# Three sets of expert rows and slots in place of two in the route of a two-stage mixture-of-experts kernel

## The chip, the cores and the metric

The kernel runs on one core of a Trainium2 chip. The metric is the device time of one execution in microseconds (us), the median of several. In the text PE is TensorE, DVE is VectorE, ACT is ScalarE, POOL is GpSimd and SP is SyncE.

## What is computed

The input is x of shape 2 x 1024 x 128. Four residual blocks follow one another, each over a layer norm: gated slot attention, a mixture of experts (8 experts, each token to its best 2), a diagonal state-space block ("space" below), and the same mixture of experts again.

```python
x = x + attn_a(layernorm(x), Wq, Wk, Wv, Wf, g_norm_w, Wo)
x = x + ffn(layernorm(x), router_w, router_b, W1, b1, W2, b2)
x = x + attn_b(layernorm(x), log_Lam_real, Lam_imag, B, C, D, log_dt, W_out, b_out)
x = x + ffn(layernorm(x), router_w, router_b, W1, b1, W2, b2)

def ffn(x, ...):
    logits = x @ router_w + router_b
    topk_scores, topk_idx = top_k(logits, 2)
    gates = softmax(topk_scores)
    # each token's row goes to its two experts; sum of gate * (relu(x @ w1 + b1) @ w2 + b2)
```

## The kernel before, in words

The work is four stages in a row: attention (about 0 to 200 us), experts (to 298 us), space (to 411 us), experts again (to the end). Each engine's instructions are written out by hand, in one fixed order per engine, and semaphores tie the engines together. An engine never passes an instruction that waits.

**Pairs.** A stage before experts runs over 8 pairs of chunks (a chunk is 64 steps of both sequences, so 128 rows; a pair is 256 rows). `over_pairs` writes out the bodies 0 to 7. `n.n` is a pair's number in the stage, `n.k` its number over both stages (the space stage's pairs have k = 8 to 15), `n.par` is `n.n` modulo 2.

**The route** (class `Route`, shared by both stages) takes a finished pair of x and sends its rows to the experts. For the space stage the steps of one pair are:
- DVE takes mean and variance (`norm_stats` L522, `norm_moments` L531, `norm_ends` L538), ACT makes 1/std and the shift (`scalar_norm` L545 and L547, `scalar_shift` L455).
- ACT writes the normed rows into `rows[...]` (`scalar_normed`, L573, and the row ids, L577). The tile holds each row twice, once for each of its two experts. Before L573 stands the wait that this case is about: the scatters that last read this tile must have landed.
- PE transposes the rows (`tensor_transposed` L584), ACT copies them to `x_t` (L614), PE makes the router's logits (L594).
- DVE picks the two best experts (L649 to L683), ACT makes the exponential of the margin (`scalar_margin` L619), DVE writes the two gates into the same tile `rows` (`gate_total` L688, `gate_first` L695, `gate_second` L699).
- PE counts ranks (`tensor_ranks` L601 and L603), DVE adds them to the next free slots (`vector_ranks` L708 and L711), and `vector_slots` ends in `slots[...]` (L733).
- POOL issues four indirect DMAs (`gpsimd_scatter`, L739), which write the rows into `expert_inputs` in HBM at the slots.

**The space stage's order** (`space_and_route`). The route is spread over three bodies. Body n of the loop runs the space block for pair n, the norm, rows, transpose and logits of pair n-1, and the choice, ranks, slots and scatter of pair n-2; it also prepares the input of pair n+2. The orders inside body n:
- PE: transpose of the input of pair n+1 (L1803), `out_of_input` (L1782, L1785), `into` for pair n+1 (L1811, L1812), transposed rows of pair n-1 (L584), ranks of pair n-2 (L601, L603), `out_of_states` (L1791, L1795), logits of pair n-1 (L594).
- ACT: copy for pair n+1 (L1993), norm and rows of pair n-1 (L545 to L577), margin of pair n-2 (L619), `x_t` of pair n-1 (L614), input norm of pair n+2 (L1977 to L1986).
- DVE: x of pair n-1 (`end`, L1895), then the turns, scans and the route's small steps in turn up to L683, then L688 to L699, the ranks (L708), `input_ends` of pair n+2 (L1859), slots (L733).

After the loop come pairs 6 and 7: rows of pair 7, place of pair 6, choice and place of pair 7, and `vector_plan` (L759 to L788). SP may load expert rows (L1543) when the plan is there and all scatters have landed (`rows_there`).

`rows` and `slots` have two tiles each, taken by `n.par`:

```python
self.rows = [sb(f"rows{i}", 2, 2, ROW) for i in range(2)]
wait(act, self.scattered(n.par), n.k_half * 64)
```

So rows of pair p wait for the scatters of pair p-2. In the space stage the rows of pair n-1 stand in body n and those scatters are issued at the end of body n-1.

Of the kernel before, what the change touches and what calls it, by code (L numbers as in the profile page):

```python
# [44 lines left out]
LATE = 4 + 3 + 1 + E + 2 + 2  # L45
SU_WEIGHTS = 4
TABLE_STEPS = 1 + 2 * LEVELS + 1

# [36 lines left out]
def wait(eng, sem, count):  # L85

    if isinstance(count, int) and count <= 0:
        return
    eng.wait_ge(sem, count)
# [52 lines left out]
def semaphores(stage, nc, prefix, names):  # L142

    sems = [nc.alloc_semaphore(name=prefix + n) for n in names.split()]
    stage.sems.extend(sems)
    return sems
# [313 lines left out]
class Route:  # L460


    def __init__(self, ctx, nc, m, prefix):
        def sb(name, *free, dt=F32):
# [11 lines left out]
            semaphores(ctx, nc, prefix, "rank_ps place moved picked slot_f slots")  # L476
        self.s.scattered0, self.s.scattered1, self.s.plan = \
            semaphores(ctx, nc, prefix, "scattered0 scattered1 plan")
        self.s.marks, self.s.rstd_log, self.s.shift = semaphores(ctx, nc, prefix, "marks rstd_log shift")
        self.s.tails_at, self.s.tails_out, self.s.planned = \  # L480
            semaphores(ctx, nc, prefix, "tails_at tails_out planned")
        self.ln = Norm(sb, "ln")
        self.rows = [sb(f"rows{i}", 2, 2, ROW) for i in range(2)]
        self.x_t = sb("x_t", 2, P)
# [11 lines left out]
        self.slot_f = sb("slot_f", 4)  # L496
        self.slots = [sb(f"slots{i}", 4, dt=U32) for i in range(2)]
        self.count = sb("count", E)
# [9 lines left out]

    def scattered(self, par):
        return (self.s.scattered0, self.s.scattered1)[par]  # L510

# [37 lines left out]
    def vector_normed(self, dve, n):  # L549
        wait(dve, self.s.rstd, n.k + 1)  # L550
        wait(dve, self.scattered(n.par), n.k_half * 64)
        for u in range(2):
            self.nc.vector.tensor_scalar(self.rows[n.par][:, u, :, 0:D],
                                         chunk_rows(self.m, n, u).unsqueeze(1).to_broadcast([P, 2, D]),
                                         self.ln.mv[:, u, 0:1], self.ln.rstd[:, u:u + 1], ALU.subtract, ALU.mult)
        ids = self.m.c["ids"][:, bass.ds(n.n * 4, 4)].rearrange("p (u k) -> p u k", u=2)
        self.nc.vector.tensor_copy(self.rows[n.par][:, :, :, D], ids).then_inc(self.s.xn, 1)

# [8 lines left out]
    def scalar_normed(self, act, n):  # L567
        nc, s, ln = self.nc, self.s, self.ln
        wait(act, s.rstd, n.k + 1)
        scalar_shift(nc, act, ln, s.shift, n.n + 1)  # L570
        wait(act, self.scattered(n.par), n.k_half * 64)
        for u in range(2):
            nc.scalar.activation(self.rows[n.par][:, u, :, 0:D],  # L573
                                 chunk_rows(self.m, n, u).unsqueeze(1).to_broadcast([P, 2, D]),
                                 ACT.Identity, bias=ln.shift[:, u:u + 1], scale=ln.rstd[:, u:u + 1])
        ids = self.m.c["ids"][:, bass.ds(n.n * 4, 4)].rearrange("p (u k) -> p u k", u=2)
        nc.scalar.copy(self.rows[n.par][:, :, :, D], ids).then_inc(s.xn, 1)  # L577

    def tensor_transposed(self, pe, n):
        m, s = self.m, self.s  # L580
        wait(pe, s.xn, n.k + 1)
        to = self.x_bank(n)
        for u in range(2):
            mm = pe.transpose(to[:, P * u:P * u + P], self.rows[n.par][:, u, 0, 0:D], m.c["ident"])  # L584
        mm.then_inc(s.x_t_ps, 1)
# [104 lines left out]
    def gate(self, n, k):  # L690
        return self.rows[n.par][:, :, k, D + 1]

# [38 lines left out]
    def slots_out(self, dve, n):  # L731
        wait(dve, self.s.slot_f, n.k + 1)
        self.nc.vector.tensor_copy(self.slots[n.par][:], self.slot_f[:]).then_inc(self.s.slots, 1)  # L733

    def gpsimd_scatter(self, pool, n, rows_out):
        wait_apart(pool, self.s.slots, n.k + 1, self.ready)
        for u in range(2):
            for k in range(2):
                self.nc.gpsimd.indirect_dma_start(  # L739
                    rows_out[:, :], bass.IndirectOffsetOnAxis(ap=self.slots[n.par][:, 2 * u + k:2 * u + k + 1], axis=0),  # L740
                    self.rows[n.par][:, u, k, :], None).then_inc(self.scattered(n.par), 16)

    def rows_there(self, eng, last):

        for par in range(2):
            eng.wait_ge(self.scattered(par), 64 * (last.k + 1) // 2)
        eng.wait_ge(self.s.tails_out, 16 * E * (last.k + 1) // NPAIR)
# [980 lines left out]
def space_and_route(ctx, nc, m, dram, late, r, ex):  # L1728

    def sb(name, *free, dt=F32):  # L1730
# [14 lines left out]
    x_t = [sb(f"x_t{i}", 2, P) for i in range(2)]  # L1745
    in_cos = sb("in_cos", B, 2, C)
    free = [part[:, i * 2 * P:(i + 1) * 2 * P] for part in late.free_after_tables for i in range(4)]
    in_sin, back_cos, back_sin = ([buf.rearrange(form, **sizes) for buf, form, sizes in (
        (free[0], "s (b u t) -> s b u t", {"b": B, "u": 2}),
        (free[1], "s (u b t) -> s u b t", {"u": 2, "b": B}),  # L1750
        (free[2], "s (u b t) -> s u b t", {"u": 2, "b": B}))])
    turned, *state = [buf.rearrange("s (b t) -> s b t", b=B) for buf in free[3:6]]
    t_ps, in_ps, out_ps = m.bank[0], (m.bank[1], m.bank[3]), m.bank[2]
# [404 lines left out]
```

## Time and profile before

| what | us |
|---|---|
| median of 3 runs | 510.06 |
| lowest and highest of them | 507.22 and 510.45 |
| the profiled execution's own time | 509.09 |
| its span, first to last instruction | 507.2 |

The profiled execution is 0.97 us under the median, and 1.9 us of its time lie around its span. The mean granted clock of PE over it is 0.839 of full speed (2.4 GHz); in a stretch a granted clock of 1.00 is 2.4 GHz and 0.50 is 1.2 GHz. In the rows below, a timeline row is a run of like instructions of one engine: start, time from the first start to the last end, line, operation, output and input tiles, and in brackets the idle time of the engine ahead of it with what released it. The tiles' buffer numbers are left out there, so `ro_rows` stands for each of its tiles.

### The profile page before, as it was taken

To read this page: it belongs to the slowest core of one execution; us is meant where nothing else is said; L and a number is where in the kernel's file an instruction comes from. 1 tells how busy PE (TensorE), PEld (TensorE's weight loads), DVE (VectorE), ACT (ScalarE), POOL (GpSimd) and SP (SyncE) were. 2 spreads that over 40 slices of the span, in tenths; PEclk is the share of its full clock that TensorE was granted. 3 is DMA by queue.
4 is the path that set the end of the run, shared out by engine and by line. 5 is a ranking of instruction groups with operands and counts; after the bars stand their busy time and mean duration, and the time that the engine had idled before them with its cause. 6 is when DMAs were issued, how large, how long until landed. Compare 5 with 4: busy or idle time off the path is not lost.

```text
span 507.2 us, 12680 instructions
## 1 busy us (share of the span) xinstructions
PE 388.7 (77%) x3381; PEld 335.9 (66%) x3381; DVE 353.2 (70%) x1509; ACT 247.9 (49%) x696; POOL 181.5 (36%) x235
## 2 busy tenths in 40 slices
PE   0499899999999975189999937768763259999950
PEld 0287677787877854179999934556553249999940
DVE  3437888888888845648988945866653628889844
ACT  1447375484573722146777714544422037777720
POOL 4699400330311306305545530034443505455440
PEclk9979999999999977569999985765555569999985
DMA  7970000000000001212222223000100212222218
GB/s 162 292 173 2 1 1 2 22 23 2 24 12 13 22 1 37 68 50 63 74 63 73 62 82 110 2 22 21 33 27 28 78 39 70 63 77 68 68 38 241
DMA packets 41050, 29.30 MB, mean 58 GB/s; under 512 B 5936, under 2 KB 37456, under 8 KB 41008
## 3 DMA queue, kind: packets, MB, share of 16 engines
q1 hardware_dynamic: 30336, 16.66, 12.7%
q0 software_dynamic: 4544, 9.38, 5.5%
q10 hardware_dynamic: 6128, 2.76, 2.0%
q8 instruction: 19, 0.31, 0.3%
q14 instruction: 23, 0.19, 0.1%
HBM read 16.23 MB, written 12.55 MB: 57 GB/s over the span
## 4 chain that ended last, share of the span: by engine, by line
PE 62%; DVE 9%; issue 9%; DMA 8%; ACT 6%; POOL 4%; DVEq 0%; ACTq 0%; SPq 0%; POOLq 0%
PE banks L1587 14%; PE banks L1597 13%; POOL expert_inputs L739 4%; DMA expert_inputs<-ro_rows,ro_slots 4%; PE banks L977 3%; PE banks L893 3%; PE banks L969 2%; PE banks L1010 2%; PE banks L1020 2%; PE banks L1579 2%; PE banks L430 2%; DMA x_rows<-in_L_attn_a_x_dram 2%; DMA results<-expert_results 2%; PE banks L1000 2%; PE banks L929 2%
## 5 line engine op out<-in xcount | busy, mean ns | idle before, releaser
L739 POOL DMA_INDIRECT expert_inputs<-ro_rows,ro_slots x64 | 62.4, 976 | 200.4 <-DVE ro_slots L733 185.4
L1566 POOL DMA_INDIRECT expert_results<-ex_y,ex_to x78 | 75.5, 968 | 96.8 <-DVE ex_y L1643 85.9
L1587 PE MATMUL banks<-ex_x_t,ex_w_of_tile 128*128 128x128 f32 x624 | 86.3, 283 | 1.4 <-ACT ex_x_t L1674 1.4
L1597 PE MATMUL banks<-ex_w_of_tile,ex_h 128*128 128x128 f32 x624 | 83.5, 277 | 0.9 <-DVE ex_h L1624 0.9
L1587 PEld LDWEIGHTS banks<-ex_x_t,ex_w_of_tile 128*128 128x128 f32 x624 | 79.2, 199 | 2.8 <-ACT ex_x_t L1674 2.8
L1597 PEld LDWEIGHTS banks<-ex_w_of_tile,ex_h 128*128 128x128 f32 x624 | 76.7, 194 | 1.3 <-issue 1.2
L1678 ACT COPY ex_w_of_tile<-w 128x512 f32 x78 | 48.2, 619 | 15.5 <-DVE plan L788 15.5
L1624 DVE TENSOR_SCALAR ex_h<-banks,b 128x128 f32<-128x128 f32 x156 | 46.8, 340 | 8.0 <-PE banks L1587 7.7
L1686 ACT ACTIVATE ex_h<-banks,b 128x128 f32<-128x128 f32 x156 | 48.4, 361 | 2.3 <-PE banks L1587 2.3
L1674 ACT COPY ex_x_t<-banks 128x128 f32<-128x128 f32 x78 | 20.8, 266 | 53.5 <-PE banks L1579 53.5
L1579 PE MATMUL banks<-const,ex_x_in 128*128 128x128 f32 x78 | 22.1, 283 | 23.7 <-issue 12.7
L1635 DVE COPY ex_w_of_tile<-w 128x512 f32 x78 | 35.7, 458 | 2.0 <-issue 1.1
L1640 DVE TENSOR_TENSOR ex_y_raw<-banks,b_all 128x128 f32<-128x128 f32 x78 | 22.7, 291 | 11.2 <-PE banks L1597 6.9
L1579 PEld LDWEIGHTS banks<-const,ex_x_in 128*128 128x128 f32 x78 | 11.5, 147 | 24.0 <-issue 24.0
L584 PE MATMUL banks<-const,ro_rows 128*128 128x128 f32 x32 | 8.9, 371 | 23.9 <-ACT ro_rows L577 22.5
L1631 DVE COPY ex_where<-ex_x_in 128x2 f32<-128x2 f32 x78 | 13.3, 171 | 18.5 <-issue 9.5
L1643 DVE TENSOR_SCALAR ex_y<-ex_y_raw,ex_where 128x128 f32<-128x128 f32 x78 | 25.9, 332 | 0.0
L584 PEld LDWEIGHTS banks<-const,ro_rows 128*128 128x128 f32 x32 | 4.2, 176 | 29.3 <-ACT ro_rows L577 26.2
L977 PE MATMUL banks<-at_state_k_t,q_t 128*128 128x64 f32 x128 | 17.7, 281 | 1.9 <-ACT at_state_k_t L1352 1.1
L977 PEld LDWEIGHTS banks<-at_state_k_t,q_t 128*128 128x128 f32 x128 | 15.5, 191 | 4.3 <-ACT at_state_k_t L1352 3.8
L545 ACT ACTIVATE ro_ln_rstd<-ro_ln_var_eps 128x2 f32<-128x2 f32 x16 | 3.3, 204 | 30.6 <-DVE ro_ln_var_eps L538 30.6
L893 PE MATMUL banks<-w_zkv,at_x_t 128*128 128x512 f32 x32 | 17.3, 668 | 0.5 <-ACT at_x_t L1296 0.5
(260 smaller groups left out, 860.4 us busy)
## 6 DMA issues: line engine op xcount, KB each, us to landing
ex_x_in<-expert_inputs SPq DMA_DIRECT2D x78, 65.0 KB
w<-in_L_ffn_W_dram SPq DMA_DIRECT2D x1, 2048.0 KB, 9.2
w<-in_L_ffn_W_dram SPq DMA_DIRECT2D x8, 256.0 KB, 7.2
results<-expert_results SPq DMA_DIRECT2D x6, 256.0 KB, 4.1
expert_results<-ex_y,ex_to POOLq DMA_INDIRECT x78
expert_inputs<-zero_rows SPq DMA_DIRECT2D x2, 520.0 KB, 8.8
expert_inputs<-ro_rows,ro_slots POOLq DMA_INDIRECT x64, 2.3
results<-expert_results SPq DMA_DIRECT2D x2, 512.0 KB, 5.8
```

Of the source, the lines that this page charges most:

```text
L739: self.nc.gpsimd.indirect_dma_start(rows_out[:, :], bass.IndirectOffsetOnAxis(ap=self.slots[n.par][:, 2 * u + k:2 * u + k + 1], axis=0), s ...
L893: mm = pe.matmul(z_ps[:, u, :], x_t[:, u, :], m.w_zkv[:], start=True, stop=True)
L977: mm = pe.matmul(e_ps[:, at:at + M], q_t[n.par][:, u, e, h // 2, :], sk_sb[u][:, M * e:M * e + M], start=False, stop=True, skip_group_chec ...
L1566: nc.gpsimd.indirect_dma_start(rows_out[:, :], bass.IndirectOffsetOnAxis(ap=to[j][:], axis=0), y[j][:], None).then_inc(stored[j], 16)
L1579: pe.transpose(x_ps[j % 2][:, 0:P], x_in[j][:, 0:D], m.c["ident"]).then_inc(s.x_t_ps, 1)
L1587: mm = pe.matmul(h_ps[j % 2][f // 2][:, P * (f % 2):P * (f % 2) + P], w1[j % GROUP][:, P * f:P * f + P], x_t[j % 2][:], start=True, stop=True)
L1597: mm = pe.matmul(y_ps[j % 2][:, 0:D], h[j % 2][:, f, :], w2[j][:, D * f:D * f + D], start=(f == 0), stop=(f == FB - 1))
L1624: ins = nc.vector.tensor_scalar(h[j % 2][:, f, :], h_ps[j % 2][1][:, P * (f % 2):P * (f % 2) + P], m.b1[:, bass.ds(owner * FB + f, 1)], 0. ...
L1635: nc.vector.tensor_copy(w2[j % GROUP][:], m.w2[:, bass.ds(owner * FF, FF)]).then_inc(s.w2, 1)
L1643: nc.vector.tensor_scalar(y[j][:], y_raw[j][:], where[j][:, 1:2], None, ALU.mult).then_inc(s.y, 1)
L1678: nc.scalar.copy(w1[j % GROUP][:], m.w1[:, bass.ds(owner * FF, FF)]).then_inc(s.w1, 1)
L1686: ins = nc.scalar.activation(h[j % 2][:, f, :], h_ps[j % 2][0][:, P * (f % 2):P * (f % 2) + P], ACT.Relu, bias=m.b1[:, bass.ds(owner * FB ...
```

## The change

`rows` and `slots` get `SETS = 3` tiles each in place of two, taken by `n.k % SETS`, and three semaphores `scattered` in place of two. Rows of pair p wait for the scatters of pair p-3. `Route` is shared, so this holds in the attention stage too. SP's wait for all scatters has one semaphore more. To make room, the space stage's `in_cos` gives up a tile of its own (1 KB of each partition) and lies in a part of the attention stage's table buffer (`free[6]`), which the stage already uses for `in_sin` and others.

```diff
+SETS = 3
...
-        self.s.scattered0, self.s.scattered1, self.s.plan = \
-            semaphores(ctx, nc, prefix, "scattered0 scattered1 plan")
+        self.s.scattered = semaphores(ctx, nc, prefix, "scattered0 scattered1 scattered2")
+        (self.s.plan,) = semaphores(ctx, nc, prefix, "plan")
...
-        self.rows = [sb(f"rows{i}", 2, 2, ROW) for i in range(2)]
+        self.rows = [sb(f"rows{i}", 2, 2, ROW) for i in range(SETS)]
...
-        self.slots = [sb(f"slots{i}", 4, dt=U32) for i in range(2)]
+        self.slots = [sb(f"slots{i}", 4, dt=U32) for i in range(SETS)]
...
-    def scattered(self, par):
-        return (self.s.scattered0, self.s.scattered1)[par]
+    def scattered(self, n):
+        return self.s.scattered[n.k % SETS]
+
+    def wait_rows_free(self, eng, n):
+        wait(eng, self.scattered(n), n.k // SETS * 64)
...
     def vector_normed(self, dve, n):
         wait(dve, self.s.rstd, n.k + 1)
-        wait(dve, self.scattered(n.par), n.k_half * 64)
+        self.wait_rows_free(dve, n)
...
         scalar_shift(nc, act, ln, s.shift, n.n + 1)
-        wait(act, self.scattered(n.par), n.k_half * 64)
+        self.wait_rows_free(act, n)
         for u in range(2):
-            nc.scalar.activation(self.rows[n.par][:, u, :, 0:D],
+            nc.scalar.activation(self.rows[n.k % SETS][:, u, :, 0:D],
...
     def gate(self, n, k):
-        return self.rows[n.par][:, :, k, D + 1]
+        return self.rows[n.k % SETS][:, :, k, D + 1]
...
-        self.nc.vector.tensor_copy(self.slots[n.par][:], self.slot_f[:]).then_inc(self.s.slots, 1)
+        self.nc.vector.tensor_copy(self.slots[n.k % SETS][:], self.slot_f[:]).then_inc(self.s.slots, 1)
...
-        for par in range(2):
-            eng.wait_ge(self.scattered(par), 64 * (last.k + 1) // 2)
+        for j, scattered in enumerate(self.s.scattered):
+            eng.wait_ge(scattered, 64 * len(range(j, last.k + 1, SETS)))
...
-    in_cos = sb("in_cos", B, 2, C)
...
+    in_cos = free[6].rearrange("s (b u t) -> s b u t", b=B, u=2)
```

No engine's instructions change their number or their order; what changes is which tile they use and which semaphore they wait on. On ACT, in body 3 of the space stage, the norm, rows and margin step stands like this before (it writes the rows of pair 2, k = 10; `ro_rows0` is tile 0, and the first L573 waits for `scattered0`, whose last scatters are those of pair 0):

```order
L545 ACTIVATE ro_ln_rstd<-ro_ln_var_eps 128x2
L547 ACTIVATE ro_ln_rstd<-ro_ln_rstd 128x2
L455 ACTIVATE ro_ln_shift<-ro_ln_minus_mean,ro_ln_rstd 128x1 x2
L573 ACTIVATE ro_rows0<-x_rows,ro_ln_shift,ro_ln_rstd 128x2x128 x2
L577 COPY ro_rows0<-const 128x4
L619 ACTIVATE ro_exp_margin<-ro_margin 128x2
L614 COPY ro_x_t<-banks 128x256
```

And with the change:

```order
L549 ACTIVATE ro_ln_rstd<-ro_ln_var_eps 128x2
L551 ACTIVATE ro_ln_rstd<-ro_ln_rstd 128x2
L456 ACTIVATE ro_ln_shift<-ro_ln_minus_mean,ro_ln_rstd 128x1 x2
L577 ACTIVATE ro_rows1<-x_rows,ro_ln_shift,ro_ln_rstd 128x2x128 x2
L581 COPY ro_rows1<-const 128x4
L623 ACTIVATE ro_exp_margin<-ro_margin 128x2
L618 COPY ro_x_t<-banks 128x256
```

Nothing moved in place: only the tile is another. In the changed kernel the first write waits for `scattered1`, whose last scatters are those of k = 7, the last pair of the attention stage.

## Rows read from the trace of the kernel before

**Rows 1.** The scatters' line: duration min/median/max, first and last start, and who waited for it
```profile
L739 POOL DMA_INDIRECT expert_inputs<-ro_rows,ro_slots x64: 962/967/1214, 88.5 to 405.4; - x64
...
  ACT ro_rows L573: 17.2, 6
```

**Rows 2.** Waits, 303 to 411 us: who waited for whom, us in total, times, longest
```profile
ACT ro_rows L573 <- DMA expert_inputs<-ro_rows,ro_slots: 17.2, 6, 3.9
```

**Rows 3.** Chain that ended last, 329 to 345 us: start, length, what
```profile
329.98 0.19 DVE ro_place L708
...
331.88 0.96 POOL expert_inputs L739
...
333.15 0.97 POOL expert_inputs L739
...
338.31 0.10 ACT ro_rows L573
...
339.54 0.69 PE banks L584 x2
...
340.94 0.19 DVE ro_place L708
```

**Rows 4.** Timeline of DVE: start, length, line, tiles, idle before and releaser
```profile
322.46 0.42 DVE L1895 TENSOR_TENSOR x_rows<-banks,x_rows 128x256 f32<-128x256 f32 x1 [0.31 <-PE banks L1795]
...
327.51 0.17 DVE L688 TENSOR_SCALAR ro_gate_sum<-ro_exp_margin 128x2 f32<-128x2 f32 x1
...
328.27 0.13 DVE L699 TENSOR_TENSOR ro_rows<-ro_rows,ro_exp_margin 128x2 f32<-128x2 f32 x1
...
331.22 0.42 DVE L1895 TENSOR_TENSOR x_rows<-banks,x_rows 128x256 f32<-128x256 f32 x1
...
333.27 0.15 DVE L538 TENSOR_SCALAR ro_ln_var_eps<-ro_ln_mv 128x2 f32<-128x2 f32 x1
...
342.83 0.42 DVE L1895 TENSOR_TENSOR x_rows<-banks,x_rows 128x256 f32<-128x256 f32 x1 [0.79 <-PE banks L1795]
...
373.46 0.17 DVE L708 TENSOR_TENSOR ro_place<-banks,next_slot 128x16 f32<-128x16 f32 x1 [0.74 <-PE banks L603]
...
384.20 0.17 DVE L708 TENSOR_TENSOR ro_place<-banks,next_slot 128x16 f32<-128x16 f32 x1 [0.75 <-PE banks L603]
```

**Rows 5.** Timeline of ACT
```profile
333.93 0.48 ACT L455 ACTIVATE ro_ln_shift<-ro_ln_minus_mean,ro_ln_rstd 128x1 f32<-128x1 f32 x2
...
392.12 1.09 ACT L573 ACTIVATE ro_rows<-x_rows,ro_ln_shift,ro_ln_rstd 128x256 f32<-128x256 f32 x2 [0.84 <-DMA expert_inputs<-ro_rows,ro_slots]
```

**Rows 6.** Timeline of PE in the space stage
```profile
327.79 1.06 PE L1812 MATMUL banks<-sp_x_t,b_in_swap 128*128 128x256 f32 x2
328.64 0.64 PE L584 MATMUL banks<-const,ro_rows 128*128 128x128 f32 x2
...
332.55 0.41 PE L1803 MATMUL banks<-const,sp_xn 128*128 128x128 f32 x2 [1.02 <-ACT sp_xn L1986]
...
335.20 1.06 PE L1812 MATMUL banks<-sp_x_t,b_in_swap 128*128 128x256 f32 x2
...
343.50 0.66 PE L1803 MATMUL banks<-const,sp_xn 128*128 128x128 f32 x2
...
347.11 1.06 PE L1812 MATMUL banks<-sp_x_t,b_in_swap 128*128 128x256 f32 x2
350.23 0.69 PE L584 MATMUL banks<-const,ro_rows 128*128 128x128 f32 x2 [2.07 <-ACT ro_rows L577]
```

**Rows 7.** PE, PEld, DVE, ACT, POOL busy, granted clock, DMA by stretch
```profile
318.00:330.00 12.00, 9.19 (x42) 7.11 (x42) 9.95 (x61) 7.04 (x25) 0.00 (x0) 0.73 0.01 2
341.00:351.60 10.60, 8.48 (x31) 6.53 (x32) 7.01 (x47) 4.67 (x16) 3.86 (x4) 0.50 0.08 25
```

**Rows 8.** Timeline of DVE: the plan's last instruction
```profile
405.11 0.17 DVE L788 SCALAR_TENSOR_TENSOR plan<-ro_three_digits,ro_four_digits 128x10 int32<-128x10 f32 x1
```

**Rows 9.** Timeline of SP: the first loads of expert rows
```profile
408.86 4.78 SPq L1543 DMA_DIRECT2D ex_x_in<-expert_inputs  x5
```

More of the change, by code:

```diff
@@ L550, in vector_normed @@
         wait(dve, self.s.rstd, n.k + 1)
-        wait(dve, self.scattered(n.par), n.k_half * 64)
+        self.wait_rows_free(dve, n)
         for u in range(2):
-            self.nc.vector.tensor_scalar(self.rows[n.par][:, u, :, 0:D],
+            self.nc.vector.tensor_scalar(self.rows[n.k % SETS][:, u, :, 0:D],
                                          chunk_rows(self.m, n, u).unsqueeze(1).to_broadcast([P, 2, D]),
@@ L556, in vector_normed @@
         ids = self.m.c["ids"][:, bass.ds(n.n * 4, 4)].rearrange("p (u k) -> p u k", u=2)
-        self.nc.vector.tensor_copy(self.rows[n.par][:, :, :, D], ids).then_inc(self.s.xn, 1)
+        self.nc.vector.tensor_copy(self.rows[n.k % SETS][:, :, :, D], ids).then_inc(self.s.xn, 1)
     def x_bank(self, n):
@@ L576, in scalar_normed @@
         ids = self.m.c["ids"][:, bass.ds(n.n * 4, 4)].rearrange("p (u k) -> p u k", u=2)
-        nc.scalar.copy(self.rows[n.par][:, :, :, D], ids).then_inc(s.xn, 1)
+        nc.scalar.copy(self.rows[n.k % SETS][:, :, :, D], ids).then_inc(s.xn, 1)
     def tensor_transposed(self, pe, n):
@@ L583, in tensor_transposed @@
         for u in range(2):
-            mm = pe.transpose(to[:, P * u:P * u + P], self.rows[n.par][:, u, 0, 0:D], m.c["ident"])
+            mm = pe.transpose(to[:, P * u:P * u + P], self.rows[n.k % SETS][:, u, 0, 0:D], m.c["ident"])
         mm.then_inc(s.x_t_ps, 1)
@@ L739, in gpsimd_scatter @@
                 self.nc.gpsimd.indirect_dma_start(
-                    rows_out[:, :], bass.IndirectOffsetOnAxis(ap=self.slots[n.par][:, 2 * u + k:2 * u + k + 1], axis=0),
-                    self.rows[n.par][:, u, k, :], None).then_inc(self.scattered(n.par), 16)
+                    rows_out[:, :], bass.IndirectOffsetOnAxis(ap=self.slots[n.k % SETS][:, 2 * u + k:2 * u + k + 1], axis=0),
+                    self.rows[n.k % SETS][:, u, k, :], None).then_inc(self.scattered(n), 16)
     def rows_there(self, eng, last):
-        for par in range(2):
-            eng.wait_ge(self.scattered(par), 64 * (last.k + 1) // 2)
+        for j, scattered in enumerate(self.s.scattered):
+            eng.wait_ge(scattered, 64 * len(range(j, last.k + 1, SETS)))
         eng.wait_ge(self.s.tails_out, 16 * E * (last.k + 1) // NPAIR)
```

## The prediction

> **What bounds the kernel now.** I read the page first, then the waits of the space stage, the chain of waits there, the timelines of its engines, and the granted clock by stretch. In the whole trace one instruction waits for the scatters' DMA: ACT at the write of the rows (L573), six times, 17.2 us in all [rows 1], and all six lie in the space stage [rows 2]. The chain [rows 3] shows what it does: place of one pair (DVE L708) at 329.98, slots, four scatters on POOL from 331.88, their landing, rows written at 338.31, transpose on PE (L584) at 339.54, place of the next pair at 340.94. That closes a ring of 10.96 us. PE's order makes it a ring: L584 for pair n-1 stands ahead of the ranks of pair n-2, so a late tile holds back the slots whose scatters free the other tile. Places then follow at 340.94, 373.46 and 384.20 [rows 3, 4] for bodies 3, 6 and 7, so bodies 4 to 6 take 32.52 us together (10.84 each) and body 7 takes 10.74.
>
> **Is the wait gone with three tiles?** From a place to the landing of its scatters are 338.31 - 329.98 = 8.33 us [rows 3]. With three tiles the rows in body n need the scatters placed in body n-2. They are wanted 4.45 us after the place of body n-1: 1.24 to L1895 (331.22), 2.05 to L538 (333.27), about 1.16 to the end of L455 (333.93 + 0.48 = 334.41) plus 0.03 [rows 4, 5]. With a body of T us they land 8.33 - T after that place, so the wait is zero for any T over 3.9 us. All bounds below are over 7. POOL needs 4 x 1.27 = 5.1 us of each body (333.15 - 331.88 [rows 3]) and isn't in the way either.
>
> **What is late next.** Three paths lead from one place to the next.
> - DVE alone: 1.24 to L1895 [rows 3, 4]; from L1895 to L688 5.05 (327.51 - 322.46) in body 2, the same instructions; L688 to the end of L699 0.89 (328.27 + 0.13 - 327.51) [rows 4]. Sum 7.2, say 7.3 with a hand-over. In bodies 6 and 7, which lack the input steps of pair n+2, less.
> - Rows: 1.24 + 2.05 + 1.17 to the unwaited L573, 1.23 from L573 to L584 (339.54 - 338.31), 1.40 from L584 to the place (340.94 - 339.54) [rows 3, 4, 5]. Sum 7.1. With PE at 1.2 GHz L1795, for which L1895 waits, ends later: L1895 came 1.89 behind the place in body 4 (342.83 - 340.94 [rows 3, 4]) instead of 1.24. Sum 7.7.
> - Through PE's own block: from the place over DVE's L1859 and ACT's input norm to L1803 2.57 (332.55 - 329.98). With the granted clock at 0.50 [rows 7], L1803 to L1812 takes 3.61 (347.11 - 343.50), L584 could follow 0.85 later (as 328.64 after 327.79), and 1.40 more make the place [rows 3, 6]. Sum 8.43. At 2.4 GHz this path is shorter (L1803 to L1812 took 2.65 in body 3 with the clock up for a part of it, 335.20 - 332.55 [rows 6]), and DVE bounds.
>
> So a body lasts 7.3 us with PE's clock up and 8.43 with it down. Before, the clock was 0.50 throughout 341 to 351.6, where PE stood for 2.07 us ahead of L584, and 0.73 in the mean over 318 to 330, bodies 1 and 2, where nothing waited for a scatter and PE stood only for a copy or a norm [rows 6, 7]. The changed bodies are most like bodies 1 and 2, which had both levels. I take the middle of the two lengths, 7.85.
>
> Here the Trainium skill bears on the case ("TensorE: Matmul & The Clock Gate", Part 1: The HAM clock gate): the low clock is the default, and sustained activity lifts it. The trace agrees in so far as the stretch with the hole had 0.50 and the one without had 0.73. Taken to the letter, with the hole gone, the rule gives rival 2 below.
>
> **The sum,** against the profiled execution's own 509.09:
> - Body 3. ACT writes the rows at 334.44 instead of 338.31, and PE becomes the bound: L584 at 335.20 + 0.85 = 336.05, place at 336.05 + 1.40 = 337.45 instead of 340.94 [rows 3, 6]. Gain 3.5.
> - Bodies 4 to 6: 3 x 7.85 = 23.55 for 32.52. Gain 9.0 (7.2 with 8.43, 10.6 with 7.3).
> - Body 7 (no L1803 or `into` on PE, so the rows path): 7.4 for 10.74. Gain 3.3 (3.0 with 7.7, 3.6 with 7.1).
> - After the loop. Rows of pair 7 wait 0.84 us for scatters (392.12) and no more [rows 5]. Gain 0.84. If PE's clock is up there, pair 6's logits come earlier too: from 0 to 1 us more, taken at 0.
> - The end of the stage keeps its distance to place 6: SP's loads at 408.86 wait for the last scatter (issued at 405.4) and its landing, the plan's last instruction being at 405.11 [rows 1, 8, 9]. Both end a fixed chain behind place 6, so both move by the whole gain. If only the scatters moved, 3.5 us would be all there is to win before the plan is last; but the plan hangs on place 7, which moves too.
> - Edits at nothing: the attention stage shows no wait for scatters [rows 1, 2], so its third tile frees nothing. `in_cos` in another place is read and written by the same instructions of the same size; cover is not needed, and an extra 0.1 us in each of 8 bodies on DVE would cost 0.8. SP's third semaphore wait: 0 to 0.1 us. The last experts stage starts earlier and is the same length; with its PE starting at the low clock as before, 0, and I leave 1 us on either side.
>
> Total 3.5 + 9.0 + 3.3 + 0.8 = 16.6: 492.5 against the profiled execution. That one is 0.97 us under the median of the runs shown, so the forecast for the median is 510.06 - 16.6 = 493.4.
>
> **Rivals.**
> 1. PE's clock stays down for the rest of the stage. Then each of bodies 4 to 6 takes 8.43 and body 7 takes 7.7: gain 3.5 + 7.2 + 3.0 + 0.8 = 14.5, median 495.6. For it: 0.50 throughout body 4 [rows 7]. Against: that body had the hole.
> 2. PE's clock comes up and stays: DVE bounds at 7.3. Gain 3.5 + 10.6 + 3.6 + 0.8 + 1.0 = 19.5, median 490.6. For it: the hole goes. Against: 0.73 in bodies 1 and 2 [rows 7], where the clock fell again without any scatter in play.
> 3. Slower: scatters stretched by a busy DVE. The change packs the scatters into a stage where DVE hardly rests; if POOL's four scatters were held by DVE's instructions, POOL would be the ring's new bound. From the first scatter at 331.88 to the end, POOL issues 32 of them, the last at 405.4 [rows 1, 3], 74.5 us with holes. At x us each they take 32x without any hole, so the change loses from x = 2.33 on. A scatter held for three DVE instructions of 0.42 us [rows 4] each would have x = 1.27 + 1.26 = 2.53, 81 us, 6.4 us more than before: median 516.5. Against: 64 scatters took 962 to 1214 ns with a median of 967 [rows 1], and the ones at 331.88 and 333.15 ran beside a DVE at work and were 1.27 us apart [rows 3, 4]. The Trainium skill ("SBUF — State Buffer", Who interferes with whom) has the mechanism: DVE in some modes and GpSimd exclude each other from a shared pair of SBUF ports for a whole instruction. The rows of this case show no such hold.
> 4. No change within 1%: the wait was named wrongly and something else holds the bodies at 10.8, or the gain is eaten at the end of the stage. Against: the landing ended all six of ACT's waits, and in the chain it stands between two places [rows 2, 3]. Median 510.1.
>
> **Chances and range.** Forecast (491.5 to 495) 0.50, rival 1 0.22, rival 2 0.20, rival 3 0.03, rival 4 0.05. The cases with a gain end between 490.6 and 495.6; 1 us of the last stage and about 1 us for the spread of a median on either side (runs of before lie 507.22 to 510.45) give 488.5 to 497.5, which leaves rivals 3 and 4 and a little of each edge outside. A measurement of this kernel tells about 1% (5 us) from no change: faster by more than that 0.93, within 0.04, slower 0.03.
>
> **What would show it right or wrong.** In the waits of the changed kernel, ACT's row L573 (L577 there) should be gone, or under 1 us in all; places should follow at 7.3 to 8.5 us; POOL's scatters should keep 967 ns; the gap between the last scatter's issue and the first load of expert rows should stay at 3.5 us (408.86 - 405.4). Where they follow at 8.4 us with the granted clock at 0.50, rival 1 holds; at 7.3 us with 0.8 and more, rival 2. The prediction is wrong if ACT still waits for scatters, if a place waits for a cause not named here (ACT's margin, input norm), or if the attention stage's length moves by more than 1 us.

## The result, and the profile after

The changed kernel takes 491.21 us (median of 4 runs, 490.29 to 493.58) against 509.06 us of the kernel before, timed beside it. The ratio is 0.966, with an interval of 0.961 to 0.971. The forecast was 493.4 for 510.06, a ratio of 0.967; its sign and its size hold, and some of its terms don't (below).

The profiled execution is the slowest of the four: its own time is 493.58 us and its span 491.6 us, against 509.09 and 507.2 before. The mean granted clock over it is 0.866 (0.839 before). Line numbers past L510 are 4 higher than before.

First comes the scatters' line, which answers to [rows 1]: duration min/median/max, first and last start, and under it who waited for it.

```profile
L743 POOL DMA_INDIRECT expert_inputs<-ro_rows,ro_slots x64: 962/967/1218, 88.1 to 387.2; - x64
...
who waited for it (us, times):
```

Nothing stands under the heading any more: the 17.2 us that ACT spent waiting for scatters to land [rows 1, 2] are gone. The last scatter starts at 387.2 instead of 405.4, 18.2 us earlier, and the median scatter still takes 967 ns. The chain of waits over body 3 (start, length, what), for [rows 3]:

```profile
329.57 0.18 DVE ro_place L712
...
331.12 0.89 ACT sp_xn L1990 x2
...
332.14 0.41 PE banks L1807 x2
...
335.24 0.85 PE banks L1816 x2
336.09 0.43 PE banks L588 x2
...
336.91 0.19 DVE ro_place L712
```

From place to place it is 7.34 us (329.57 to 336.91), where it was 10.96. POOL is no longer in this chain. It now goes from the place over the input norm (ACT L1990) to PE's own block (L1807 to L1816), to the transposed rows (L588) and the next place, which is the prediction's third path. The later places, with the pieces between them, stand in DVE's timeline (in brackets the idle time ahead and what ended it), for [rows 4]:

```profile
345.02 0.17 DVE L712 TENSOR_TENSOR ro_place<-banks,next_slot 128x16 f32<-128x16 f32 x1 [1.16 <-PE banks L607]
...
346.87 0.42 DVE L1899 TENSOR_TENSOR x_rows<-banks,x_rows 128x256 f32<-128x256 f32 x1 [0.74 <-PE banks L1799]
...
351.93 0.17 DVE L692 TENSOR_SCALAR ro_gate_sum<-ro_exp_margin 128x2 f32<-128x2 f32 x1
...
352.74 0.17 DVE L712 TENSOR_TENSOR ro_place<-banks,next_slot 128x16 f32<-128x16 f32 x1
...
360.79 0.17 DVE L712 TENSOR_TENSOR ro_place<-banks,next_slot 128x16 f32<-128x16 f32 x1 [1.61 <-PE banks L607]
...
361.78 0.42 DVE L1899 TENSOR_TENSOR x_rows<-banks,x_rows 128x256 f32<-128x256 f32 x1
...
363.81 0.20 DVE L542 TENSOR_SCALAR ro_ln_var_eps<-ro_ln_mv 128x2 f32<-128x2 f32 x1
...
367.09 0.17 DVE L712 TENSOR_TENSOR ro_place<-banks,next_slot 128x16 f32<-128x16 f32 x1
```

Two rows of other engines complete the last of these bodies: ACT writes the rows (as [rows 5]), and PE transposes them. PE's timeline also shows how one body's clock fell (as [rows 6]):

```profile
365.03 1.09 ACT L577 ACTIVATE ro_rows<-x_rows,ro_ln_shift,ro_ln_rstd 128x256 f32<-128x256 f32 x2
```

```profile
347.93 0.69 PE L1786 MATMUL banks<-b_out_rows,const 1*128 1x256 f32 x2
...
351.38 0.44 PE L588 MATMUL banks<-const,ro_rows 128*128 128x128 f32 x2 [1.25 <-ACT ro_rows L581]
...
355.29 0.66 PE L1807 MATMUL banks<-const,sp_xn 128*128 128x128 f32 x2 [0.89 <-ACT sp_xn L1990]
355.88 1.22 PE L1786 MATMUL banks<-b_out_rows,const 1*128 1x256 f32 x2
...
366.26 0.44 PE L588 MATMUL banks<-const,ro_rows 128*128 128x128 f32 x2 [2.66 <-ACT ro_rows L581]
```

The granted clock in each of these bodies (columns: stretch, length, busy time of PE, PEld, DVE, ACT and POOL with counts, granted clock, share of DMA, GB/s), for [rows 7]:

```profile
329.60:336.90 7.30, 6.12 (x31) 5.03 (x32) 6.96 (x47) 4.55 (x16) 3.90 (x4) 0.77 0.10 32
336.90:345.00 8.10, 6.84 (x31) 5.49 (x31) 6.85 (x47) 4.60 (x17) 4.10 (x4) 0.68 0.12 38
345.00:352.70 7.70, 5.78 (x31) 4.53 (x32) 6.84 (x47) 4.68 (x16) 4.12 (x4) 0.89 0.11 35
352.70:360.70 8.00, 7.11 (x31) 5.60 (x31) 5.95 (x42) 4.48 (x16) 3.88 (x4) 0.57 0.11 36
360.70:367.10 6.40, 3.57 (x27) 2.95 (x27) 5.92 (x38) 2.62 (x10) 3.65 (x4) 1.00 0.10 34
```

The clock changes level within most of these bodies: 0.77, 0.68, 0.89, 0.57 and then 1.00. PE stood for 1.25 us ahead of L588 at 351.38 and for 0.89 us ahead of L1807 at 355.29; L1786, which took 0.69 us at 347.93, takes 1.22 us at 355.88.

The gains, place by place, with the places of before from [rows 3, 4] and 394.74 and 398.36 for pairs 6 and 7 (376.56 and 380.19 after):

| stretch | before | after | forecast | gain |
|---|---|---|---|---|
| up to the place at 329.98 | | | 0 | 0.4 |
| body 3 | 10.96 | 7.34 | 7.47 | 3.6 |
| bodies 4 to 6 | 32.52 | 23.88 | 23.55 | 8.6 |
| body 7 | 10.74 | 6.30 | 7.4 | 4.4 |
| to pair 6's place | 10.54 | 9.47 | 9.70 | 1.1 |

They sum to 18.2 us, the 18.2 of the last scatter. Of these some 2.6 us are lost again behind the last scatter: the span is only 15.6 us shorter. SP's first load of expert rows, for [rows 9]:

```profile
391.86 23.20 SPq L1547 DMA_DIRECT2D ex_x_in<-expert_inputs  x14
```

It starts at 391.86, 17.0 us earlier: the distance from the last scatter's issue to it grew from 3.5 to 4.7 us, which takes 1.2. The other 1.4 fall in the last stage. The granted clock in its first 8 us was 0.71 before and is 0.53 now (the same columns as above; before, then after):

```profile
411.00:419.00 8.00, 7.28 (x45) 6.59 (x46) 3.51 (x15) 4.38 (x13) 0.15 (x1) 0.71 0.20 50
```

```profile
393.80:401.80 8.00, 7.25 (x33) 6.58 (x34) 2.19 (x10) 3.60 (x10) 0.00 (x0) 0.53 0.17 44
```

The first experiment asks whether these two losses belong to the change.

### The profile page after: what moved, and what is told of

The parts are those of the page before. It is cut to its first block, busy times and chain, and to the rows that moved or that the text cites. A ratio compares the mean times of both kernels' runs of the same rounds, so it can differ in the third digit from the quotient of the medians.

```text
span 491.6 us, 12679 instructions
## 1 busy us (share of the span) xinstructions
PE 379.7 (77%) x3381; PEld 329.5 (67%) x3381; DVE 353.1 (72%) x1509; ACT 247.6 (50%) x696; POOL 181.2 (37%) x235
## 4 chain that ended last, share of the span: by engine, by line
PE 67%; DVE 11%; issue 7%; ACT 6%; DMA 6%; POOL 1%; DVEq 1%; ACTq 0%; SPq 0%; POOLq 0%
PE banks L1591 15%; PE banks L1601 13%; PE banks L981 3%; PE banks L897 3%; PE banks L973 2%; PE banks L1014 2%; PE banks L1024 2%; PE banks L1583 2%; PE banks L431 2%; DMA results<-expert_results 2%; DMA x_rows<-in_L_attn_a_x_dram 2%; PE banks L1004 2%; PE banks L933 2%; PE banks L965 2%; PE banks L915 1%
## 5 line engine op out<-in xcount | busy, mean ns | idle before, releaser
L1682 ACT COPY ex_w_of_tile<-w 128x512 f32 x78 | 48.3, 619 | 15.5 <-DVE plan L792 15.5
L1583 PE MATMUL banks<-const,ex_x_in 128*128 128x128 f32 x78 | 22.2, 285 | 25.6 <-issue 13.7
L1583 PEld LDWEIGHTS banks<-const,ex_x_in 128*128 128x128 f32 x78 | 11.6, 149 | 25.9 <-issue 25.9
L1635 DVE COPY ex_where<-ex_x_in 128x2 f32<-128x2 f32 x78 | 13.1, 168 | 20.6 <-PE banks L1583 10.9
L981 PEld LDWEIGHTS banks<-at_state_k_t,q_t 128*128 128x128 f32 x128 | 15.5, 191 | 4.3 <-ACT at_state_k_t L1356 3.7
L588 PE MATMUL banks<-const,ro_rows 128*128 128x128 f32 x32 | 8.2, 348 | 12.4 <-ACT ro_rows L581 10.9
L1366 ACT ACTIVATE at_probs<-at_logits 128x512 f32<-128x512 f32 x8 | 5.1, 632 | 24.7 <-DVE at_logits L1196 24.7
```

The source lines that it names most:

```text
L981: mm = pe.matmul(e_ps[:, at:at + M], q_t[n.par][:, u, e, h // 2, :], sk_sb[u][:, M * e:M * e + M], start=False, stop=True, skip_group_chec ...
L1583: pe.transpose(x_ps[j % 2][:, 0:P], x_in[j][:, 0:D], m.c["ident"]).then_inc(s.x_t_ps, 1)
L1682: nc.scalar.copy(w1[j % GROUP][:], m.w1[:, bass.ds(owner * FF, FF)]).then_inc(s.w1, 1)
```

## The experiments

Each kernel was timed against the kernel before in the same session; a ratio is to that kernel, with its 95% interval. A body's length is taken from place to place, or from one pair's first scatter to the next pair's.

**The changed kernel once more.** No edit; a second profile.

> The changed kernel itself, beside the next three on the same chip. Every theory: ratio to before 0.963 to 0.970, places of the space stage 7.3 to 8.2 us apart. In its first profile the last experts stage came 1.3 us later to speed than in the kernel before and the last scatter landed 1.2 us later. If these are chance of the run, the span here is 1 to 2.5 us shorter than the 491.6 of that profile; if they belong to the change, it stays there.

Measured: 490.07 us, ratio 0.966 (0.962 to 0.970), span 487.2. Bodies 3 to 7 take 6.92, 8.36, 7.33, 7.98 and 7.63 us, 38.2 in all (37.5 in the first profile, 38.4 in the forecast), with the granted clock at 1.00, 0.59, 0.77, 0.68 and 0.72: it came up and went down in other bodies than in the first profile. The last scatter starts at 384.74 and the first load at 388.62, a distance of 3.88. From PE's first product of the last stage (L1583) to the end are 96.6 us; the kernel before has 96.2, the first profile of after 97.8. So neither the 1.2 nor the 1.4 us need be a cost of the change: both lie within what the same kernel varies by. Over the other profiles below the distance runs from 3.55 to 4.67 us and the last stage from 96.4 to 97.8. The profile below with nothing but `in_cos` moved, which has two sets, has 4.18 us and 97.4 us, the latter with a clock of 0.54 over the stage's first 8 us.

The span is 4.4 us shorter than in the first profile, more than the 1 to 2.5 that were expected. 0.8 us of it is the distance and 1.2 the last stage. The rest lies further ahead: the place ahead of body 3 stands at 326.00 in place of 329.57, 3.6 us earlier, while the stretch from there to the last scatter takes 1.1 us more. Half of the 3.6 us lies ahead of pair 2's L1807 (315.12 for 316.92). The other half lies between it and the place, in bodies 1 and 2 (10.88 us for 12.65), where the granted clock was 1.00 in the repeat and 0.73 in the first profile. So the clock of these bodies differs from run to run as well.

**The place of `in_cos` alone.** The kernel before with the only other edit of the diff:

```diff
-    in_cos = sb("in_cos", B, 2, C)
...
+    in_cos = free[6].rearrange("s (b u t) -> s b u t", b=B, u=2)
```

> The kernel before with only in_cos moved into the attention stage's table buffer; two sets stay. Theory (the third tile frees the rows, placement is nothing): the time of the kernel before, ratio 0.995 to 1.005, ACT still waits about 17 us for scatters. Rival (the gain is one of placement): 0.98 or less.

Measured: 507.86 against 508.22 us, ratio 1.000 (0.996 to 1.004), and ACT still waits 17.8 us for scatters. The move costs and gains nothing that can be measured, so the gain is the third set's.

**The third set without its use in the space stage.** The changed kernel, with the old wait put back in the space stage alone:

```diff
     def wait_rows_free(self, eng, n):
+        if n.before:
+            two_back = n.k - 2
+            wait(eng, self.s.scattered[two_back % SETS], (two_back // SETS + 1) * 64)
         wait(eng, self.scattered(n), n.k // SETS * 64)
```

> The changed kernel, three tiles each, but in the space stage the rows of a pair wait for the scatters of the pair two back as well, as with two tiles; the attention stage is left as changed. Theory: the wait alone carries the gain and only in the space stage, so the kernel before's time is back, ratio 0.995 to 1.005, and bodies 4 to 7 take 10.7 to 10.9 us again. Rival (a third tile or the attention stage brings a part by itself): 0.97 to 0.99.

Measured: 508.5 against 508.22 us, ratio 1.001 (0.997 to 1.005). Within this interval all of the gain goes with this one wait, and none that can be measured lies in the attention stage, where the third set stayed. From pair to pair, first scatter to first scatter, it is 10.3 to 11.1 us again (10.5 to 11.1 in the kernel before; 10.7 to 10.9 had been expected). ACT's timeline shows the wait back in its old places and sizes; these are three of its six rows:

```profile
338.51 1.09 ACT L580 ACTIVATE ro_rows<-x_rows,ro_ln_shift,ro_ln_rstd 128x256 f32<-128x256 f32 x2 [3.81 <-issue]
...
349.08 1.09 ACT L580 ACTIVATE ro_rows<-x_rows,ro_ln_shift,ro_ln_rstd 128x256 f32<-128x256 f32 x2 [3.79 <-issue]
...
392.38 1.09 ACT L580 ACTIVATE ro_rows<-x_rows,ro_ln_shift,ro_ln_rstd 128x256 f32<-128x256 f32 x2 [0.85 <-ACT ro_ln_shift L456]
```

Two of the releasers read "issue" and one an instruction of ACT itself, though what ACT waits for is the scatters' semaphore. The lengths (3.81 and 3.79 us, and 0.85 after the loop, for up to 3.9 and 0.84 before [rows 2, 5]) and the edit tell it; by the releaser's name alone it would have been missed.

**A fourth set.** `SETS = 4`, a fourth semaphore, and two small tiles moved to make room:

```diff
-SETS = 3
+SETS = 4
...
-        self.s.scattered = semaphores(ctx, nc, prefix, "scattered0 scattered1 scattered2")
+        self.s.scattered = semaphores(ctx, nc, prefix, "scattered0 scattered1 scattered2 scattered3")
...
-    xn = sb("xn", 2, D)
-    x_t = [sb(f"x_t{i}", 2, P) for i in range(2)]
+    x_t = [late.free_after_attention[:, i, :].rearrange("p (u t) -> p u t", u=2) for i in range(2)]
...
+    xn = free[7].rearrange("p (u d) -> p u d", u=2)
```

> Four sets in place of three, with the space stage's xn and x_t moved into buffers that the attention stage no longer uses. Theory: with three tiles the scatters land about 3 us ahead of need, so a fourth tile frees nothing: 0.3% around the changed kernel, ratio to before 0.963 to 0.969. Rival (with three tiles the rows still wait now and then): 1 to 3 us less than the changed kernel, ratio 0.960 or less.

Measured: 489.72 us, ratio 0.966 (0.959 to 0.973), the same as the changed kernel's. Three sets take the wait away, and a fourth frees nothing that can be measured.

**Two sets, and the ring opened by order.** The kernel before, with the ranks of pair n-2 ahead of the transposed rows of pair n-1 on PE, and the margin ahead of the rows on ACT:

```diff
-            if not is_first(n):
-                r.tensor_transposed(pe, n.step(-1))
             if n.n >= 2:
                 r.tensor_ranks(pe, n.step(-2))
+            if not is_first(n):
+                r.tensor_transposed(pe, n.step(-1))
...
                 r.scalar_norm(act, n.step(-1))
-                r.scalar_normed(act, n.step(-1))
             if n.n >= 2:
                 r.scalar_margin(act, n.step(-2))
             if not is_first(n):
+                r.scalar_normed(act, n.step(-1))
```

> The kernel before with two tiles, but PE takes the ranks of pair n-2 ahead of the rows' transpose of pair n-1, and ACT the margin of pair n-2 ahead of the rows of pair n-1. Theory (the ring closes through the order on PE and ACT): the slots no longer stand behind the late rows. The ring then runs over two bodies: landing 8.3, L584 1.2, states to L1895 2.1 to 2.6, DVE to the next place 5.9, so 17.5 to 18.1 or about 9 us a body. Gain 3.5 in body 3, 4 x 1.8 later, some 10.5 us: ratio 0.977 to 0.985, ACT's wait for scatters stays but shorter in its effect. Rival (two tiles bound the bodies whatever the order): 10.8 us a body, ratio 0.995 to 1.005.

Measured: 497.03 us, ratio 0.978 (0.971 to 0.985). The places in DVE's timeline:

```profile
329.05 0.18 DVE L708 TENSOR_TENSOR ro_place<-banks,next_slot 128x16 f32<-128x16 f32 x1 [1.15 <-PE banks L603]
...
337.05 0.18 DVE L708 TENSOR_TENSOR ro_place<-banks,next_slot 128x16 f32<-128x16 f32 x1 [0.32 <-PE banks L603]
...
347.12 0.17 DVE L708 TENSOR_TENSOR ro_place<-banks,next_slot 128x16 f32<-128x16 f32 x1 [0.23 <-PE banks L603]
...
354.17 0.17 DVE L708 TENSOR_TENSOR ro_place<-banks,next_slot 128x16 f32<-128x16 f32 x1
...
364.38 0.17 DVE L708 TENSOR_TENSOR ro_place<-banks,next_slot 128x16 f32<-128x16 f32 x1 [0.98 <-PE banks L603]
```

They alternate: 8.00, 10.07, 7.05, 10.21. Two bodies together take 18.07, 17.12 and 17.26 us (17.5 to 18.1 had been expected), as a ring does that closes only over two bodies. ACT still waits for scatters, 10.0 us in five waits, shorter and longer in turn:

```profile
345.23 1.09 ACT L573 ACTIVATE ro_rows<-x_rows,ro_ln_shift,ro_ln_rstd 128x256 f32<-128x256 f32 x2 [0.30 <-DMA expert_inputs<-ro_rows,ro_slots]
...
355.28 1.09 ACT L573 ACTIVATE ro_rows<-x_rows,ro_ln_shift,ro_ln_rstd 128x256 f32<-128x256 f32 x2 [3.02 <-DMA expert_inputs<-ro_rows,ro_slots]
```

So the landing alone did not make 10.84 us per body. The order, which held back the next slots behind the late rows, did its part, and another order without a further tile gives 2.2% of the 3.4%.

The experiment moved the order on two engines at once, and the rows of before show why PE's alone would have done little. ACT's margin (L619) stands behind the late rows (L573) just as PE's ranks do, and DVE's gates (L688 to L699) wait for it ahead of the place. In body 6 of the kernel before:

```profile
372.15 0.17 DVE L688 TENSOR_SCALAR ro_gate_sum<-ro_exp_margin 128x2 f32<-128x2 f32 x1 [2.99 <-ACT ro_exp_margin L619]
...
372.55 0.17 DVE L699 TENSOR_TENSOR ro_rows<-ro_rows,ro_exp_margin 128x2 f32<-128x2 f32 x1
```

The gates are done at 372.72, and the place at 373.46 [rows 4] comes 0.74 us later; in body 3 this is 0.41 us. With the ranks alone moved ahead, the place would have gained no more than these 0.4 to 0.7 us in a body, an estimate from these rows that was not tried.

**Three sets and the same order on PE.** The changed kernel with the first half of that edit:

> The changed kernel with PE taking the ranks of pair n-2 ahead of the rows' transpose of pair n-1 in the bodies. Theory (after the change the bodies are bound by PE's block at the low clock and by DVE at the high one, not by tiles): the ranks come 0.3 to 0.45 us earlier where DVE waits for L607, the rows' transpose as much later, so 0 to 1.5 us less. Rival (the order on PE is still what holds the ring, as in the kernel before): 5 us and more less.

Measured: 489.28 us, ratio 0.962 (0.958 to 0.966) against 0.966 (0.962 to 0.970) for the changed kernel in the same session. The intervals overlap. The order is worth little once the wait is gone, and these runs do not tell a little from nothing.

**The order after the loop.** The changed kernel, with pair 6's ranks ahead of pair 7's transposed rows there:

```diff
         over_pairs(body, NPAIR)
-        r.tensor_transposed(pe, LAST2)
         r.tensor_ranks(pe, LAST2.step(-1))
+        r.tensor_transposed(pe, LAST2)
```

> The changed kernel with, after the loop, PE's ranks of pair 6 ahead of the transpose of pair 7. Theory: place 6 comes 3 us earlier, the scatters of pair 6 fill the hole of 4.7 us on POOL, and the last scatter then hangs on the slots of pair 7 alone: 1.5 us less. Rival (the stage ends by the plan or by place 7 anyway): 0.

Measured: 491.33 us, ratio 0.967 (0.963 to 0.971): not to be told from the changed kernel. The profile shows the step itself, in POOL's timeline, pair 6's first scatter and the stage's last:

```profile
374.45 0.97 POOL L743 DMA_INDIRECT expert_inputs<-ro_rows,ro_slots  x1 [0.88 <-DVE ro_slots L737]
...
385.63 0.97 POOL L743 DMA_INDIRECT expert_inputs<-ro_rows,ro_slots  x1 [0.30 <-issue]
```

Pair 6's scatters start 3.9 us earlier than after the change (378.31), but after the change the last eight keep POOL busy in one piece (8.9 us from 378.31 to the last at 387.20), and here POOL waits for pair 7's slots in between: the last one starts at 385.63, 1.6 us earlier than 387.20. The repeat of the changed kernel began its bodies earlier, so the fair measure is from pair 5's first scatter to the last of all: 16.8 us here, 18.4 and 18.6 in the two profiles without this order. The first load (SP's timeline) stands the whole 1.6 us earlier than in the first profile:

```profile
390.30 24.91 SPq L1547 DMA_DIRECT2D ex_x_in<-expert_inputs  x15
```

That is 0.3% of the time, which these runs can't show.

**The clock held up.** The changed kernel with two products on PE behind the logits in bodies 0 to 5. They write a bank that holds nothing then, and nobody reads them:

```diff
             if not is_first(n):
                 r.tensor_logits(pe, n.step(-1))
+            if n.n < NPAIR - 2:
+                keep_busy(pe, m, m.bank[4], 2)
```

> The changed kernel with two extra products of 128x256 on PE (into a bank that nobody reads) behind the logits of bodies 0 to 5, where PE stands 0.4 to 1.4 us. Theory (the term between 7.3 and 8.43 us a body is PE's clock): the granted clock in the space stage's bodies goes from 0.5 to 1.0 mixed to nearly 1.0, bodies 4 to 6 take 7.3 to 7.5 us in place of 8.1, 7.7 and 7.9, 1 to 2 us less in all. Rival (the clock is no bound): nothing, or 0.5 to 2 us more for the products where they delay L1807.

Measured: 486.54 us, ratio 0.957 (0.954 to 0.961). The second measurement, on another chip, asks whether this gain was chance, and its profile is the one shown:

> The kernel with three sets and the two extra products again. Theory (PE's clock is the term between 7.3 and 8.43 us a body, and DVE alone needs under 7): ratio to before 0.953 to 0.961, places of bodies 3 to 6 within 7.0 us of each other, granted clock over 0.9 in them. Rival (the first run's gain was chance of the chip): 0.963 to 0.970.

Measured: 486.69 us, ratio 0.956 (0.952 to 0.960), span 485.4. Two stretches of it (columns as above), its places, and PE's timeline in the second of them:

```profile
334.70:341.50 6.80, 5.84 (x35) 4.23 (x35) 6.70 (x49) 4.58 (x16) 4.04 (x5) 1.00 0.12 39
341.50:348.40 6.90, 5.95 (x36) 4.33 (x36) 6.80 (x51) 4.58 (x16) 4.15 (x5) 1.00 0.13 40
```

```profile
334.67 0.17 DVE L712 TENSOR_TENSOR ro_place<-banks,next_slot 128x16 f32<-128x16 f32 x1
...
341.53 0.17 DVE L712 TENSOR_TENSOR ro_place<-banks,next_slot 128x16 f32<-128x16 f32 x1
...
348.38 0.17 DVE L712 TENSOR_TENSOR ro_place<-banks,next_slot 128x16 f32<-128x16 f32 x1
```

```profile
342.67 1.11 PE L431 MATMUL banks<-const 128*128 128x256 f32 x4
344.08 0.41 PE L1807 MATMUL banks<-const,sp_xn 128*128 128x128 f32 x2 [0.30 <-ACT sp_xn L1992]
...
347.08 0.44 PE L588 MATMUL banks<-const,ro_rows 128*128 128x128 f32 x2 [0.45 <-ACT ro_rows L581]
```

The clock is 1.00, and the bodies last 6.86 and 6.85 us, less than the 7.3 to 7.5 that were expected. The two products (L431) take 1.11 us at a place where PE had nothing to do; ahead of L1807 it now stands for 0.30 us where it stood for 0.41 to 1.26. Bodies 3 and 6 have 1.00 as well. Bodies 6 and 7 have no such products, and the clock fell in body 7 (0.68 over 354.6 to 361.5) and was 0.50 after the loop (361.5 to 371.3). Against the changed kernel the ratio is 0.9573 / 0.9663 = 0.991 in the session that had both.

**The same with the ranks ahead,** in the bodies and after the loop (the two edits shown above on top of this one):

> Three sets, the two extra products, and PE's ranks of pair n-2 ahead of the transpose of pair n-1 in the bodies and after the loop. Theory: with the clock up DVE bounds the bodies, so the order on PE brings nothing there (0 to 0.3 us a body), and the order after the loop 1.5 us: 1 to 3 us less than the run beside it with the products alone. Rival (the hole on POOL after pair 5 costs nothing): the same within 0.3%.

Measured: 486.14 us, ratio 0.957 (0.952 to 0.962), the same as without; 1 to 3 us less had been expected. Its first bodies, from one first scatter to the next, are 7.10, 7.02 and 7.01 us, some 0.17 longer each than the 6.93, 6.85 and 6.85 without the order, and after the loop pair 6's first scatter follows 6.35 us behind pair 5's (362.87 to 369.22) where it was 9.75 (363.38 to 373.13), while the last scatter waits for pair 7's slots. From pair 0's first scatter to the last it is 51.7 us, and 52.4 without the order. The 0.7 us are 0.15% of the time, too little for these runs to show.

**Two sets with the clock held up.** The same two products in the kernel before:

> The kernel before with two sets and the two extra products on PE: the clock's part alone. Theory (the scatters' landing bounds the ring whatever the clock): L584 to the place takes 1.0 in place of 1.4 us at best, 0 to 0.4 us a body, bodies of 10.3 to 10.8 us: ratio 0.994 to 1.002. Rival (most of the gain of the change is the clock coming up once PE has no holes): 0.985 or less.

Measured: 507.18 against 509.78 us, ratio 0.995 (0.992 to 0.998). In the waits of its space stage (who waited for whom, us in total, times, longest) the scatters' row is as it was:

```profile
ACT ro_rows L573 <- DMA expert_inputs<-ro_rows,ro_slots: 16.5, 6, 4.2
```

The mean clock over 340 to 372 us rose to 0.66 from 0.50 in the kernel before (as in [rows 7]), and the pairs' scatters still follow at 10.2 to 11.1 us (10.5 to 11.1 before). With two sets the ring through the scatters' landing sets the body, not the clock. What the products give is 0.5% here and 0.9% with three sets, where PE's block is on the path. Most of the 0.5% lies ahead of body 3: from PE's first L1803 of the stage (307.11) to pair 0's first scatter (330.00) it is 22.9 us in place of 24.6, and from there to the last scatter 72.7 in place of 73.5. So in the bodies with the ring the same products bring 0.8 us with two sets. With three they bring 3.3 us against the first profile of the changed kernel and 4.5 us against the repeat (52.4 for 55.7 and 56.9).

Not tried: two tiles of slots with three of rows; with two sets, the order on PE alone or on ACT alone; and scatters made slower on purpose, for rival 3's point of 2.33 us.

## Why the prediction was right, and where it was not

- **What bounds the kernel.** The named wait was the bound. Putting it back, and it alone, gives back the whole time (1.001, 0.997 to 1.005). That the order closes the ring is shown by the two bodies of 17.1 to 18.1 us with another order. The prediction named PE's order alone. The rows of before show a second way, through ACT's margin and DVE's gates, only 0.4 to 0.7 us shorter. It changes nothing in the sum, as a third tile opens both, but by the estimate above PE's order alone would hardly have opened the ring.
- **Is the wait gone with three tiles?** Yes: nobody waits for the scatters, and the fourth set adds nothing. By the prediction's own terms the scatters land 8.33 - T after a place and are wanted 4.45 after it, which leaves 2.4 to 4.2 us for bodies of 6.30 to 8.11 us.
- **Body 3:** 7.34 for 7.47, bounded by PE's block as said; the pieces were taken from the same body, whose clock had come up for a part of it. In the repeat it had a clock of 1.00 and took 6.92.
- **Bodies 4 to 6:** 23.88 for 23.55, and 23.7 in the second profile (8.36, 7.33 and 7.98). The middle between a high and a low clock was a choice, not a derivation. The clocks 0.68, 0.89 and 0.57 bear out that both levels occur, but that the number came so close is in part luck: the high end was too long (with the clock at 1.00 the three bodies take 6.86, 6.85 and, for body 6 without the input steps, 6.39, in place of 7.3 each). The middle between 8.43 and these lengths would have been 22.7 us, 1.2 under the 23.88; the mean clock of the three bodies, 0.71, lay below the middle of the two levels.
- **Body 7 is the mis-sized term:** 6.30 for 7.4, with 7.1 given as its lowest. (In the repeat it had a clock of 0.72 and took 7.63.) The step that failed is the lengths of the DVE and the rows path "with PE's clock up". They were built from pieces that hold matmuls at the low clock: 1.40 from L584 to the place, with the clock at 0.50, and 1.24 from the place to L1895, where it came up only on the way (L1791 took 0.95 us there, 0.69 at the high clock and 1.20 at the low one). At a granted clock of 1.00 the first is 0.99 (360.79 to 361.78) and the last 0.83 (366.26 to 367.09). The rows path is then 0.99 + 2.03 + 1.22 + 1.23 + 0.83 = 6.30, which is body 7, and the DVE path 1.0 + 5.06 (346.87 to 351.93) + 0.81 (351.93 to 352.74) = 6.87, which is the 6.86 and 6.85 of the bodies with the clock held up. The DVE path was put 0.4 us too long and the rows path 0.8.
- **After the loop:** 1.07 for 0.84.
- **Sum between the place at 329.98 and that of pair 6:** 17.8 for 16.6. The body 7 term is 1.1 of these 1.2 us. In the repeat it is 16.7 (from the place at 326.00 to pair 6's at 374.09 are 48.09 us there, 7.34 + 23.88 + 6.30 + 9.47 = 46.99 in the first profile, and 64.76 before).
- **"The end keeps its distance", and the last stage "0, and 1 us on either side".** The first profile lost 2.6 us against this, the repeat 0.4 in the distance and 0.4 in the last stage. The distance and the last stage vary by 0.8 and 1.2 us between the two profiles of one kernel, and by 1.2 and 1.6 over all. The first profile of after had both at their long end and was the slowest of its four runs, so its 18.2 us at the last scatter became 15.5 in its time, while the medians lie 17.9 apart. That the forecast's 16.6 lies between these two says little; the terms above say more.
- **`in_cos` at nothing, attention at nothing:** shown by 1.000 (0.996 to 1.004) and by 1.001 with the third set left in the attention stage, both within 0.4 to 0.5%. The attention stage's last scatter starts at 210.11 in place of 210.58.
- **Rival 1** (the clock stays down) is out: the bodies' clocks are 0.57 to 1.00. **Rival 2** (it comes up and stays) did not come of itself. The Trainium skill's rule that was weighed there ("TensorE: Matmul & The Clock Gate", Part 1: The HAM clock gate) agrees with the trace in its direction: with the hole of 2.07 us and more gone the clock rose from 0.50. Rival 2's reading of it, that the clock would then stay up, did not come true: it fell again in bodies that had only holes of 0.3 to 1.3 us. Made to stay up, it gives 0.956 to 0.957 of the time before, 487.7 to 488.3 on 510.06, while rival 2 had said 490.6. Its end too was built with the long pieces, and it left out that the clock also shortens the stretch ahead of pair 0's first scatter (23.0 us with the products, 24.5 and 22.7 in the two profiles without them).
- **Rival 3** (scatters held by DVE): 962, 967 and 1218 ns beside bodies with DVE busy for 6.84 of 7.70 us, against 962, 967 and 1214 before, so no such hold. The point of 2.33 us itself was not tried. **Rival 4** is out by the interval.

## What to carry to other kernels

When one wait for a DMA repeats at a fixed pitch, follow it once around: landing, the instruction that waits, what is queued behind it on its own engine and on the next, and whether that is what issues the transfer which frees the other buffer. If so, a third buffer and a change of order (on every engine where something is queued behind the wait) both open the ring; the order came to some two thirds of the gain here (2.2% of 3.4%) and takes no memory. When adding up the path that comes next, take every piece that has a matmul in it at the clock for which the sum is meant, and once the wait is gone look at the engine clock: where PE's own work was on the path, two idle products per body gave another 0.9%.

## What the runs showed that was not expected

- **The clock can fall in bodies whose holes are short.** In bodies 3 to 6 of the changed kernel, whose holes on PE were 0.3 to 1.3 us long, the granted clock was 0.57 to 0.89. With two idle products more in bodies 0 to 5 (1.11 us each time) it was 1.00 in bodies 3 to 6. The holes of one body don't settle its clock: in the repeat it was 1.00 in body 3 with holes of 0.3 to 1.3 us, and in the first profile it was 1.00 in body 7, which had a hole of 2.66 us. What the chip goes by is not shown here, only that the products kept the clock up.
- **The first bodies of the space stage vary too.** In the changed kernel the place ahead of body 3 stood at 329.57 and 326.00 in two profiles, and half of the difference goes with the clock in bodies 1 and 2 (0.73 and 1.00).
- **The wait for the last scatters varies by itself.** From the issue of the last one to SP's first load lie 3.5 to 4.7 us, and 3.9 and 4.7 in two profiles of one kernel.
- **The last stage's start has a price that varies too:** a granted clock of 0.53 or 0.71 over its first 8 us goes with a stage of 97.8 or 96.2 us, for the same instructions. Kernels with two sets show both ends (97.8 and 96.2), and so do kernels with three (97.8 and 96.4).
- **A DMA's wait can go under another name.** With the old wait put back, 3.8 us of waiting for a DMA's semaphore were put down to "issue".
